# Routed x and h turned by DMA transposes of rows with both half-precision parts, in a decoder layer with mixture of experts

## The chip, the cores and the metric

The kernel runs on one core of a Trainium2 chip. The metric is the device time of one execution in microseconds; lower is better. PE is TensorE, DVE is VectorE, ACT is ScalarE, POOL is GpSimd, SP is SyncE, which here only issues DMAs.

## The reference, cut to what matters

```
x = x + attn(layernorm(x))            # RWKV time mix (t) and channel mix (c)
x = x + xattn(layernorm(x), ctx)      # a WKV scan with ctx as values (d)
x = x + ffn(layernorm(x))             # mixture of experts

def ffn(x):                           # 2048 tokens, H=256, I=640
    scores = sigmoid(x @ w_router.T)            # 8 experts
    w, i = top_k(scores, 2);  w = w / sum(w)
    out  = sum over the 2 chosen experts e of w_e * down_e(silu(gate_e(x)) * up_e(x))
    out += sum over 2 shared experts of down_j(silu(gate_j(x)) * up_j(x))
```

x and ctx are (16, 128, 256) in f32. The reference computes every expert for every token; the kernel computes the chosen ones alone.

## The kernel before, in words

**Items.** The 2048 tokens are eight items of two sequences (256 tokens). For each item four parts run one after another: t and c (the attention block), d (the scan), and e (the two shared experts, five steps of e_g, e_u and e_down). Parts of several items are interleaved. The order is written out for each engine as a long list of calls (`t_k(0); t_v(0); ...`), and so are SP's queue of DMAs and, in the table BANK, which of four PSUM banks a step takes. An engine works through its list in order and waits at semaphores; whatever stands behind a waiting step waits with it.

**Weights.** Expert weights come as f32 pieces (load_raw), are split into a high and a low half-precision part (p_hi on ACT, L607; p_lo on DVE, L715) and for the eight routed experts stored in DRAM (store_pair) and loaded again as W (load_weights). Constants come by load_consts (L235 to L237): vec holds the vectors of the layer norms and mixes, rw the router's weights. DVE makes `mixes` of them (L693 to L700) before t_stats(0).

**x of an item for the experts.** d_xf (ACT, L562) normalises x into xf, twice per token (once for each of its two choices), beside a weight and a number of the token. PE turns it (d_xfT, L1139). ACT copies the turned x as f16 (d_xhi, L567) and as f32 (d_xT, L572), DVE makes the low part (d_xlo, L852). e_g and e_u (shared_part, L1163) multiply high·high, low·high and high·low. The f32 copy goes into the router's logits (d_lg, L1143).

**Routing.** For each pair of items: DVE ranks the scores (r_rank, L870), PE counts the tokens ahead of each one by f32 matmuls with a lower triangle and with ones (r_prefix, L1152 to L1161), DVE makes the slots (r_slot, L890) and weights (r_w, L904), and POOL scatters the rows of 258 f32 (256 of x, weight, token) into `rows` in DRAM with eight indirect DMAs (r_scatter, L405 to L418). `rows` has been zeroed by DMAs (zero_rows, L289). d_xf of the next items waits until the scatter has read xf.

**Routed blocks.** After the last scatter first_x (L296) loads the first two blocks. 39 blocks of 128 rows follow, each of one expert:

- SP: load_x (L281 to L287) loads the block's rows as m_x, 128 x 258 f32.
- PE: turn_x (L1209) turns m_x in two f32 pieces into PSUM; gate_up (L1230) has 18 matmuls, into three banks; turn_h (L1240) turns m_h in five pieces; down (L1248) has 15 matmuls, one block behind gate_up. `step` (L1255) sets the order: turn_h(b-1), gate_up(b), turn_x(b+1), down(b-1).
- ACT: x_high (L610) and h_high (L625) copy from PSUM to f16; silu (L617).
- DVE: x_low (L961) makes the low part and copies weight and token; gate (L970); h_low (L979); take_y (L983) multiplies the down result with the weight into m_y.
- POOL: add_to_out (L420) copies the token numbers (m_to, L424) and adds m_y to `out` by an indirect DMA (L426). Each waits until the one before has landed (semaphore acc_out), since two blocks can hold the same token.

Of the kernel before, what the change touches and what calls it, by code (L numbers as in the profile page):

```python
# [42 lines left out]
ROW = H + 2  # L43
W_COL, ID_COL = H, H + 1
# [15 lines left out]
VECS = ["ln1_g", "ln1_b", "ln2_g", "ln2_b", "tm_mk", "tm_mv", "tm_mr", "cm_mk", "cm_mr", "tm_first", "w", "u"]  # L60
SEMS = """waited_dve waited_pool consts x_in xres_in ctx_in memset ident neg_first pool_consts zero_cols w_row mixes
# [11 lines left out]
def build(nc, x, ctx, vecs, attn_w, expert_w, router_w, out):  # L73
    with ExitStack() as held:
# [3 lines left out]
        S["b_in"] = [held.enter_context(nc.semaphore(f"b_in{k}")) for k in range(2)]  # L78
# [3 lines left out]
        rows = nc.dram_tensor("rows", [E_R * CAPACITY, ROW], F32).ap()  # L82
# [5 lines left out]
        def kept(name, shape, dt=F32):  # L88
# [12 lines left out]
        lower, ones = kept("r_lower", [P, P]), kept("r_ones", [P, P])  # L101
# [3 lines left out]
        ids0 = kept("r_ids0", [P, PAIR_TILES, TOPK])  # L105
# [3 lines left out]
        block_w, block_to = kept("block_w", [P, BLOCKS]), kept("block_to", [P, BLOCKS], U32)  # L109
        Ws = kept("Ws", [P, E_S, 2, EXPERT_COLS], F16)  # L110
        x3 = [kept(f"x3_{k}", tokmaj) for k in range(2)]
        xhi = [kept(f"xhi_{k}", [P, HC * TOK], F16) for k in range(2)]
        xlo = [kept(f"xlo_{k}", [P, HC * TOK], F16) for k in range(2)]
        G = dict(
            sg=[kept(f"g_sg{k}", [P, 2 * TOK]) for k in range(2)], h=[kept(f"g_h{k}", [P, 2 * TOK]) for k in range(2)],
            hi=[kept(f"g_hi{k}", [P, 2 * TOK], F16) for k in range(2)], lo=[kept(f"g_lo{k}", [P, 2 * TOK], F16) for k in range(2)])
        xf = kept("xf", [P, PAIR_TILES, TOPK, ROW])
# [6 lines left out]
            rank=kept("r_rank", four), sel=kept("r_sel", four), pick=kept("r_pick", [P, TOPK, PAIR_TILES, E_R]),  # L124
# [3 lines left out]
        with ExitStack() as early:  # L128
            zeros = sb(early, "zeros", [P, PAIR_TILES * ROW])
        tables = dict(le=kept("q_le", [P, BLOCKS, E_R]), lq=kept("q_lq", [P, 2, BLOCKS, E_R]))  # L130
        kept("rest_of_zeros", [P, PAIR_TILES * ROW - 3 * BLOCKS * E_R])
        before_staging = nc.sbuf_bytes_remaining
        with ExitStack() as staging:
# [3 lines left out]
        M = dict(  # L137
            x=[kept(f"m_x{k}", [P, ROW]) for k in range(2)], xhi=kept("m_xhi", [P, H], F16), xlo=kept("m_xlo", [P, H], F16),
            sg=kept("m_sg", [P, INNER]), h=kept("m_h", [P, INNER]), hhi=kept("m_hhi", [P, INNER], F16),
            hlo=kept("m_hlo", [P, INNER], F16), y=[kept(f"m_y{k}", [P, H]) for k in range(2)],  # L140
            to=[kept(f"m_to{k}", [P, 1], U32) for k in range(2)])
# [87 lines left out]
        def _(sp):  # L229
# [66 lines left out]
            def first_x():  # L296
                sp.wait_ge(S["r_route"], 2)
                sp.wait_ge(S["r_scattered"], 16 * TOPK * PAIR_TILES * ROUTES)
                sp.wait_ge(S["zeroed"], 16 * E_R * ROUTES)
                load_x(0, 0)  # L300
                load_x(1, 1)

            load_x_item(0); load_attention(1); load_ctx(0); load_attention(0); load_residual_x(0); load_attention(2)
            load_raw(0)(0); load_raw(1)(0); load_consts(); zero_rows(6)(0); zero_rows(0)(0); zero_rows(2)(0); zero_rows(5)(0)
            zero_rows(7)(0); zero_rows(3)(0); zero_rows(1)(0); zero_rows(4)(0); load_x_item(1); load_raw(2)(0); load_raw(3)(0)
            zero_rows(6)(1); zero_rows(0)(1); load_residual_x(1); zero_rows(2)(1); zero_rows(5)(1); zero_rows(7)(1)
            zero_rows(3)(1); zero_rows(1)(1); zero_rows(4)(1); load_x_item(2); load_raw(0)(1); zero_rows(6)(2); load_raw(1)(1)
            zero_rows(0)(2); zero_rows(2)(2); zero_rows(5)(2); zero_rows(7)(2); zero_rows(3)(2); zero_rows(1)(2); zero_rows(4)(2)
            load_residual_x(2); load_x_item(3); zero_rows(6)(3); load_ctx(1); load_raw(2)(1); zero_rows(0)(3); zero_rows(2)(3)
            zero_rows(5)(3); zero_rows(7)(3); load_raw(3)(1); zero_rows(3)(3); zero_rows(1)(3); zero_rows(4)(3); load_x_item(4)  # L310
            load_raw(0)(2); load_residual_x(3); load_raw(1)(2); load_ctx(2); load_x_item(5); load_residual_x(4); load_raw(2)(2)
            store_pair(0)(2); load_raw(3)(2); store_pair(1)(2); load_raw(0)(3); store_pair(2)(2); load_raw(1)(3); store_pair(3)(2)
            load_ctx(3); load_x_item(6); store_base(0); load_raw(2)(3); store_pair(0)(3); load_raw(0)(4); store_pair(2)(3)
            load_raw(3)(3); store_pair(1)(3); load_residual_x(5); load_raw(2)(4); store_pair(0)(4); load_raw(1)(4)
# [17 lines left out]
        def _(pool):  # L332
# [1024 lines left out]
```

## Time and profile before

| what | value |
|---|---|
| median of 3 runs | 711.24 us (709.25 to 712.35) |
| the profiled execution, its own time | 711.27 us |
| its span, first to last instruction | 709.5 us |
| mean granted clock of TensorE | 0.957 |
| PE busy | 614.6 us (87%) |
| DVE, ACT, POOL busy | 436.6 (62%), 400.6 (56%), 188.6 (27%) |
| items, to the first gate | 0 to 469.89 us |
| routed blocks | 469.89 to 709.5 us |

The profile is one execution on the chip. Busy times count instructions of an engine; register, semaphore and DMA-issuing instructions are not counted. The chain of waits goes back from the last instruction, at each step to what released it. The windows view cuts the span into stretches and gives each engine's busy time in it. L with a number is the line in the program.

### The profile page before, as it was taken

Reading aid. Unit: us, or ns where it says so; the run is one execution under the profiler, and the core shown is the slowest. Engines: PE = TensorE matmul, PEld = TensorE weight load, DVE = VectorE, ACT = ScalarE, POOL = GpSimd, SP = SyncE. Lnnn points to the kernel's source line nnn. Section 1 sums busy time; section 2 is a strip of 40 time slices with the busy share of each in tenths; the row PEclk is TensorE's granted clock in tenths of the full one; section 3 lists DMA queues with packets and bytes.
Section 4 is the critical chain, followed back from the end, with each engine's and each line's share of the span. In section 5 each row is a group of like instructions: output and inputs, shape, how many; then the busy total and the mean of one; then the engine's idle time right before and its main releaser. Section 6 shows DMA issues by size and latency. Waiting matters only on the chain.

```text
span 709.5 us, 13690 instructions
## 1 busy us (share of the span) xinstructions
PE 614.6 (87%) x4120; PEld 492.6 (69%) x4121; DVE 436.6 (62%) x860; ACT 400.6 (56%) x701; POOL 188.6 (27%) x293
## 2 busy tenths in 40 slices
PE   0458659899999999999998788969999999999991
PEld 0336448778888888888887577736777766677770
DVE  0243494687888986976978787724555545555550
ACT  0545688997879877879496556213333333333330
POOL 0221122145252142320124201401223233322322
PEclk9979659999999999999999999989999999999997
DMA  9585373014265323674926945821332222233221
GB/s 334 212 297 181 141 229 136 32 60 127 68 204 183 101 71 91 222 207 158 347 59 198 378 195 204 288 66 38 49 50 45 45 46 50 46 47 50 45 31 23
DMA packets 39391, 94.98 MB, mean 134 GB/s; under 512 B 4400, under 2 KB 22576, under 8 KB 38960
## 3 DMA queue, kind: packets, MB, share of 16 engines
q1 hardware_dynamic: 32192, 85.01, 35.7%
q0 software_dynamic: 7152, 9.34, 8.0%
q8 instruction: 30, 0.49, 0.3%
q14 instruction: 17, 0.14, 0.1%
HBM read 50.26 MB, written 44.07 MB: 133 GB/s over the span
## 4 chain that ended last, share of the span: by engine, by line
PE 77%; issue 5%; DMA 4%; DVE 4%; POOL 4%; ACT 3%; SPq 1%; POOLq 0%; ACTq 0%; DVEq 0%
PE psum L1072 14%; PE psum L1169 12%; PE psum L1079 10%; PE psum L1220 9%; PE psum L1222 9%; PE psum L1221 9%; PE psum L1203 6%; PE psum L1245 3%; POOL rows L417 2%; PE psum L1066 2%; DMA rw<-router_w 2%; DMA rows<-xf,r_ix 1%; PE psum L1215 1%; DMA out<-m_y,m_to 1%; PE psum L1148 1%
## 5 line engine op out<-in xcount | busy, mean ns | idle before, releaser
L1169 PE MATMUL psum<-xhi,Ws 128*128 128x256 f16 x640 | 114.1, 274 | 9.3 <-DVE g_h L945 6.0
L1169 PE MATMUL psum<-xlo,Ws 128*128 128x256 f16 x320 | 87.8, 274 | 0.0
L1220 PE MATMUL psum<-W,m_xhi 128*128 x234 | 81.4, 348 | 1.1 <-DVE m_xlo L965 1.1
L1221 PE MATMUL psum<-W,m_xhi 128*128 x234 | 81.4, 348 | 0.0
L1222 PE MATMUL psum<-W,m_xlo 128*128 x234 | 81.4, 348 | 0.0
L426 POOL DMA_INDIRECT out<-m_y,m_to x39 | 61.1, 1566 | 70.3 <-DVE m_y L988 68.7
L1169 PEld LDWEIGHTS psum<-xhi,Ws 128*128 128x128 f16 x640 | 63.2, 99 | 18.7 <-issue 10.8
L630 ACT ACTIVATE m_hhi<-psum 128x640 f16<-128x640 f32 x39 | 27.5, 705 | 69.2 <-PE psum L1245 69.2
L1072 PE MATMUL psum<-c_mk_,aw_c 128*128 128x256 f32 x256 | 63.9, 398 | 3.0 <-issue 2.8
L981 DVE TENSOR_TENSOR m_hlo<-psum,m_hhi 128x640 f16<-128x640 f32 x39 | 32.2, 825 | 47.8 <-ACT m_hhi L630 47.8
L417 POOL DMA_INDIRECT rows<-xf,r_ix x32 | 40.1, 1254 | 74.7 <-DVE xf L907 49.3
L1079 PE MATMUL psum<-aw_c,c_st_ 128*128 128x256 f32 x256 | 57.9, 380 | 0.7 <-ACT c_st_ L526 0.7
L1203 PE MATMUL psum<-Ws,g_hi 128*128 128x256 f16 x320 | 54.6, 273 | 3.7 <-DVE g_lo L953 3.7
L1072 PEld LDWEIGHTS psum<-c_mk_,aw_c 128*128 128x128 f32 x256 | 49.7, 201 | 10.6 <-issue 3.9
L1220 PE MATMUL psum<-W,m_hhi 128*128 x195 | 53.2, 273 | 1.7 <-DVE m_hlo L981 1.7
L1221 PE MATMUL psum<-W,m_hhi 128*128 x195 | 53.2, 273 | 0.0
L1222 PE MATMUL psum<-W,m_hlo 128*128 x195 | 53.2, 273 | 0.0
L1079 PEld LDWEIGHTS psum<-aw_c,c_st_ 128*128 128x128 f32 x256 | 47.8, 190 | 7.2 <-ACT c_st_ L526 1.1
L975 DVE TENSOR_TENSOR m_h<-m_sg,psum 128x512 f32<-128x512 f32 x39 | 26.8, 687 | 40.4 <-PE psum L1222 40.4
L1203 PE MATMUL psum<-Ws,g_lo 128*128 128x256 f16 x160 | 43.6, 273 | 0.0
L623 ACT ACTIVATE m_sg<-psum 128x128 f32<-128x128 f32 x39 | 10.8, 278 | 54.0 <-PE psum L1222 54.0
L1220 PEld LDWEIGHTS psum<-W,m_xhi 128*128 128x128 f16 x234 | 23.1, 99 | 21.8 <-issue 4.0
(219 smaller groups left out, 1385.1 us busy)
## 6 DMA issues: line engine op xcount, KB each, us to landing
raw<-expert_w SPq DMA_DIRECT2D x40, 480.0 KB, 4.3
rows<-zeros SPq DMA_DIRECT2D x32, 516.0 KB, 7.6
pairs<-pair SPq DMA_DIRECT2D x32, 480.0 KB, 5.3
W<-pairs SPq DMA_DIRECT2D x8, 1920.0 KB, 11.0
m_x<-rows SPq DMA_DIRECT2D x39, 129.0 KB, 2.1
xin<-x SPq DMA_DIRECT2D x8, 256.0 KB, 3.3
ctxin<-ctx SPq DMA_DIRECT2D x8, 256.0 KB, 5.5
xres<-x SPq DMA_DIRECT2D x8, 256.0 KB, 3.1
```

Of the source, the lines that this page charges most:

```text
L417: g.indirect_dma_start(out=rows, out_offset=bass.IndirectOffsetOnAxis(ap=R["ix"][q % 2][:, j, m:m + 1], axis=0), in_=xf[:, m, j, :], in_of ...
L426: g.indirect_dma_start(out=out, out_offset=bass.IndirectOffsetOnAxis(ap=M["to"][k][:], axis=0), in_=M["y"][k][:], in_offset=None, compute_ ...
L630: act_fn(M["hhi"][:], pH, ACT.Identity).then_inc(S["b_hhi"], 1)
L975: v.tensor_tensor(M["h"][:, 0:512], M["sg"][:, 0:512], pU, ALU.mult).then_inc(S["b_h"], 1)
L981: v.tensor_tensor(M["hlo"][:], pH, M["hhi"][:], ALU.subtract).then_inc(S["b_hlo"], 1)
L1072: last = pe.matmul(ps[:, m * TOK:(m + 1) * TOK], w[:, c, o * P:(o + 1) * P], src[:, c, :], start=(c == 0), stop=(c == HC - 1))
L1079: last = pe.matmul(ps[:, n * H:(n + 1) * H], src[:, c, n * P:(n + 1) * P], w[:, c, :], start=(c == 0), stop=(c == inputs - 1))
L1169: last = pe.matmul(ps[:, m * TOK:(m + 1) * TOK], Ws[:, s, part, at:at + P], rhs[:, c * TOK:(c + 1) * TOK], start=(c == 0 and part == 0 and ...
L1203: last = pe.matmul(pE[:, n * H:(n + 1) * H], h[u % 2][:, a], Ws[:, s, part, at:at + H], start=(p == 0 and m == 0 and n == 0 and h is G["hi ...
L1220: pe.matmul(ps, x_of(0, c), w_of(0, c), start=(c == 0), stop=False)
L1221: pe.matmul(ps, x_of(0, c), w_of(1, c), start=False, stop=False)
L1222: last = pe.matmul(ps, x_of(1, c), w_of(0, c), start=False, stop=(c == inputs - 1))
```

## The change

- **Rows in half precision.** A row in DRAM holds 256 high and 256 low parts of x in f16, and at each end 16 elements for weight and token, 544 in all. Each token's two rows are one tile (xrow) sent from two offsets, so that weight and token of choice 0 stand at one end and those of choice 1 at the other, with zeros opposite; the sum of the ends is the pair. d_xf now writes an own tile xf, d_high (ACT) and d_low (DVE) write its parts into xrow.
- **Shared x.** turn_shared_x(i) on SP turns xrow by two DMA transposes into xs, which e_g and e_u read. d_xhi and d_xlo go. Logits still come from PE's f32 turn.
- **Routed x and h.** load_x is a DMA transpose of 128 x 512 f16 (128 KB) and a DMA of the ends (128 x 2 x 2 f32). turn_h is a DMA transpose of 128 x 1280 f16 (320 KB) on SP. PE's turns, x_high and x_low go; h_high and h_low read m_h in SBUF.
- **Down two blocks behind**: down(b-2) stands behind gate_up(b). PSUM for gate and up is doubled; m_y, m_sum and m_to have three buffers. DVE sums the ends and makes m_to (row_ends_of), which waits for acc_out.
- **Prefix sums in f16**: r_lower, r_ones and r_sel.
- **Vectors first**: vec is the first DMA; rw has a semaphore of its own; mix_constants comes behind t_stats(0). All lists of calls and BANK are new.

```
-                sp.dma_start(rw[:], router_w).then_inc(S["consts"], 16)
+            def load_router():
+                sp.dma_start(rw[:], router_w).then_inc(S["router_in"], 16)
+            def turn_shared_x(i):
+                sp.wait_ge(S["d_low"], i + 1)
+                after(sp, S["e_u"], i - 1, E_STEPS)
+                for n in range(NS):
+                    sp.dma_start_transpose(xs[i % 2][:, :, n, :], xrow[:, i % 2 * NS + n, X_AT:X_AT + 2 * H]).then_inc(S["shared_x"][i % 2], 16)
...
             def load_x(b, k):
-                    sp.wait_ge(S["b_xT"], b - 1)
-                    sp.wait_ge(S["b_to"], b - 1)
-                    sp.wait_ge(S["b_w"], b - 1)
+                    wait_apart(sp, (S["b_gu"], (b - 1) * 3), (S["b_sum"], b - 1))
...
-                sp.dma_start(M["x"][k][:], rows[bass.ds(at * P, P), :]).then_inc(S["b_in"][k], 16)
+                sp.dma_start_transpose(M["x"][k][:], rows[bass.ds(at * P, P), X_AT:X_AT + 2 * H]).then_inc(S["b_in"][k], 16)
+                sp.dma_start(M["ends"][k][:], row_ends[bass.ds(at * P, P)]).then_inc(S["b_ends"][k], 16)
+
+            def turn_h(b, k):
+                waits = [(S["b_hlo"], b + 1)]
+                if not isinstance(b, int) or b > 1:
+                    waits.append((S["b_down"], b - 1))
+                wait_apart(sp, *waits)
+                sp.dma_start_transpose(M["hT"][k][:], M["parts"][k][:].rearrange("p a h -> p (a h)")).then_inc(S["b_hT"][k], 16)
...
             def add_to_out(b, third):
...
+                    pool.wait_ge(S["b_y"], b + 1)
+                    wait_apart(pool, (S["acc_out"], b * 16))
...
+            def row_ends_of(b, k, third):
+                n = 16 * (b // 2 + 1) if isinstance(b, int) else 8 * (b - k) + 16
+                dve.wait_ge(S["b_ends"][k], n)
+                if not isinstance(b, int) or b > 2:
+                    dve.wait_ge(S["acc_out"], (b - 2) * 16)
+                    dve.wait_ge(S["b_y"], b - 2)
+                v.tensor_tensor(M["sum"][third][:], M["ends"][k][:, 0, :], M["ends"][k][:, 1, :], ALU.add).then_inc(S["b_sum"], 1)
+                wait_apart(dve, (S["b_sum"], b + 1))
+                v.scalar_tensor_tensor(M["to"][third][:], M["sum"][third][:, 1:2], block_ok[:, bass.ds(b, 1)],
+                                       block_spare[:, bass.ds(b, 1)], ALU.mult, ALU.add).then_inc(S["b_to"], 1)
...
+                    gate(b, k)
+                    row_ends_of(b, k, third)
+                    take_y(b - 2, k, (third + 1) % 3)
+                    h_low(b, k)
```

The first places of SP's queue, before (xin and xres are x of an item, raw expert weights, aw the attention's weights):

```order
L241 DMA xin<-x 128x512
L233 DMA aw_c<-attn_w 128x2560
L249 DMA ctxin<-ctx 128x512
L233 DMA aw_t<-attn_w 128x2048
L245 DMA xres<-x 128x512
L233 DMA aw_c<-attn_w 128x2048
L254 DMA raw<-expert_w 128x960 x2
L236 DMA vec<-vecs 128x24
L237 DMA rw<-router_w 128x16
```

and now:

```order
L244 DMA vec<-vecs 128x24
L270 DMA raw<-expert_w 128x960
L257 DMA xin<-x 128x512
L247 DMA rw<-router_w 128x16
L241 DMA aw_t<-attn_w 128x2048
L270 DMA raw<-expert_w 128x960 [waits p_lo1]
L257 DMA xin<-x 128x512 [waits t_xn]
L261 DMA xres<-x 128x512
L241 DMA aw_c<-attn_w 128x2048
```

vec moved from ninth to first; a piece of raw weights waits for p_lo ahead of item 1's x, xres and aw_c.

One block of the routed loop on DVE, before (m_hlo is the low part of h, m_sg the silu, b_down says that PE's down is done):

```order
L981 TENSOR_TENSOR m_hlo<-psum,m_hhi 128x640 [waits b_hhi]
L973 ISA [waits b_hT]
L974 ISA [waits b_silu]
L975 TENSOR_TENSOR m_h<-m_sg,psum 128x512 [waits b_gu]
...
L977 TENSOR_TENSOR m_h<-m_sg,psum 128x128 [waits b_silu]
...
L965 TENSOR_TENSOR m_xlo<-psum,m_xhi 128x256 [waits b_gu]
...
L966 COPY block_w<-m_x 128x1
...
L967 SCALAR_TENSOR_TENSOR block_to<-m_x,block_ok,block_spare 128x1
...
L217 ISA [waits b_w,b_down]
L988 ISA [waits acc_out]
L988 TENSOR_SCALAR m_y<-psum,block_w 128x256
```

and now (m_parts holds both parts of h):

```order
L1008 ISA [waits b_hlo,b_hhi]
L1009 ISA [waits b_silu]
L1010 TENSOR_TENSOR m_h<-m_sg,psum 128x512 [waits b_gu]
...
L1012 TENSOR_TENSOR m_h<-m_sg,psum 128x128 [waits b_silu]
...
L999 TENSOR_TENSOR m_sum<-m_ends 128x2 [waits b_y,acc_out]
...
L1001 ISA [waits b_sum]
L1001 SCALAR_TENSOR_TENSOR m_to<-m_sum,block_ok,block_spare 128x1
L1020 TENSOR_SCALAR m_y<-psum,m_sum 128x256 [waits b_down]
L1016 TENSOR_TENSOR m_parts<-m_h,m_parts 128x640 [waits b_hhi]
```

The wait for acc_out moved from m_y to m_sum, which stands ahead of m_y. Before, m_y of block b-2 waited for the accumulation of block b-4 (two buffers); now m_sum of block b waits for that of block b-3, and m_y of block b-2 comes behind it. On SP one block of the loop now has two DMAs of rows and the turn of h behind them:

```order
L300 ISA [waits b_gu,b_sum]
L300 TENSOR_LOAD block_rows
...
L301 DMA_TRANSPOSE m_x<-rows 128x4x128
...
L302 DMA m_ends<-rows 128x2x2
L225 REGISTER_ALU [waits b_hlo]
L309 DMA_TRANSPOSE m_hT<-m_parts 128x10x128 [waits b_down]
```

where before there was one DMA, m_x, behind b_w, b_to and b_xT.

## Rows read from the trace of the kernel before

**Rows 1.** The page: its head, and part 1, busy us (share of span) of engines.

```profile
span 709.5 us, 13690 instructions
PE 614.6 (87%) x4120; PEld 492.6 (69%) x4121; DVE 436.6 (62%) x860; ACT 400.6 (56%) x701; POOL 188.6 (27%) x293
```

**Rows 2.** Windows: stretch, length, busy us of PE, PEld, DVE, ACT, POOL, clock, DMA, GB/s.

```profile
25.00:145.00 120.00, 88.46 (x360) 71.94 (x360) 62.23 (x109) 85.13 (x154) 23.97 (x55) 0.84 0.46 161
145.00:376.00 231.00, 227.11 (x1589) 200.43 (x1588) 188.61 (x325) 189.92 (x318) 66.88 (x105) 0.99 0.46 145
376.00:470.00 94.00, 74.92 (x612) 63.66 (x612) 70.48 (x131) 45.59 (x70) 24.52 (x29) 0.97 0.68 245
470.00:475.00 5.00, 5.00 (x13) 1.79 (x13) 0.00 (x0) 0.60 (x1) 0.18 (x1) 0.50 0.10 26
475.00:702.00 227.00, 218.05 (x1547) 154.06 (x1545) 111.97 (x270) 75.58 (x154) 66.74 (x77) 1.00 0.28 44
505.64:511.28 5.64, 5.64 (x42) 3.99 (x41) 2.89 (x7) 1.97 (x4) 1.75 (x2) 1.00 0.31 47
```

**Rows 3.** The chain that ended last, 679.9 to 692 us: start us, us, what.

```profile
680.07 0.55 PE psum L1245 x5
...
683.86 0.22 PE psum L1215 x2
...
685.72 0.55 PE psum L1245 x5
```

**Rows 4.** Waits: engine, line, waited for: us in total, times, longest.

```profile
POOL m_to L424 <- DMA out<-m_y,m_to: 94.7, 38, 3.6
```

**Rows 5.** Timeline of DVE and POOL, 470 to 515 and 685 to 709.5 us.

```profile
487.57 0.48 DVE L988 TENSOR_SCALAR m_y<-psum,block_w 128x256 f32<-128x256 f32 x1
488.86 1.62 POOL L426 DMA_INDIRECT out<-m_y,m_to  x1 [18.66 <-DVE m_y L988]
...
701.84 1.56 POOL L426 DMA_INDIRECT out<-m_y,m_to  x1 [0.82 <-POOL m_to L424]
```

**Rows 6.** Groups by line and form: busy us, mean ns | idle before, and releasers.

```profile
L426 POOL DMA_INDIRECT out<-m_y,m_to x39 | 61.1, 1566 | 70.3 <-DVE m_y L988 68.7 <-POOL m_to L424 1.7
L988 DVE TENSOR_SCALAR m_y<-psum,block_w 128x256 f32<-128x256 f32 x39 | 18.9, 484 | 6.8 <-DMA out<-m_y,m_to 2.8 <-PE psum L1222 0.8 <-issue 0.2
L967 DVE SCALAR_TENSOR_TENSOR block_to<-m_x,block_ok,block_spare 128x1 f32 x34 | 7.1, 209 | 0.0
L966 DVE COPY block_w<-m_x 128x1 f32 x34 | 4.9, 143 | 0.0
```

**Rows 7.** The chain that ended last, 0 to 25 us.

```profile
5.31 11.82 DMA rw<-router_w
...
18.44 0.67 DVE t_st L704 x2
...
23.66 1.09 PE psum L1066 x4
```

**Rows 8.** DMA issues: count, KB each, median us from issue to landing.

```profile
m_x<-rows SPq DMA_DIRECT2D x39, 129.0 KB, 2.1
xin<-x SPq DMA_DIRECT2D x8, 256.0 KB, 3.3
...
out<-m_y,m_to POOLq DMA_INDIRECT x39, 3.8
```

**Rows 9.** The chain that ended last, 340 to 476 us.

```profile
391.29 6.33 DMA rows<-xf,r_ix
...
447.20 0.91 PE psum L1160 x8
...
469.89 0.60 PE psum L1220
```

**Rows 10.** DMA queues, 520 to 680 us: packets, MB, share of 16 engines.

```profile
q0 software_dynamic: 4130, 3.76, 20.7%
q1 hardware_dynamic: 4032, 3.70, 8.6%
```

More of the change, by code:

```diff
@@ L136, in build @@
             staged = before_staging - nc.sbuf_bytes_remaining
[L137 to L141, printed above, removed]
+        M |= dict(
+            x=[kept(f"m_x{k}", [P, 2 * HC, P], F16) for k in range(2)], sg=kept("m_sg", [P, INNER]),
+            parts=[kept(f"m_parts{k}", [P, 2, INNER], F16) for k in range(2)], hT=[kept(f"m_hT{k}", [P, 2 * IC, P], F16) for k in range(2)],
+            ends=[kept(f"m_ends{k}", [P, 2, 2]) for k in range(2)], sum=[kept(f"m_sum{k}", [P, 2]) for k in range(3)],
+            to=[kept(f"m_to{k}", [P, 1], U32) for k in range(3)])
         rest_of_staging = staged - (before_staging - nc.sbuf_bytes_remaining)
@@ L305, in _ @@
[L305 to L308, printed above, removed]
@@ new lines, in _ @@
+            store_pair(1)(9); load_raw(0)(9); store_pair(2)(8); load_weights(5); turn_shared_x(7); load_weights(6)
+            store_pair(3)(9); load_raw(2)(9); store_pair(0)(9); store_base(6); store_pair(2)(9); first_x(); load_weights(7)
+            store_base(7)
+            for b in range(GROUPS_FROM):
+                load_x(b + 2, b % 2)
+                turn_h(b, b % 2)
+            with sp.Fori(0, GROUPS - 1) as group:
+                for k in range(UNROLL):
+                    b = group * UNROLL + GROUPS_FROM + k
+                    load_x(b + 2, (GROUPS_FROM + k) % 2)
+                    turn_h(b, (GROUPS_FROM + k) % 2)
@@ L329, in _ @@
+            for b in range(BLOCKS - UNROLL, BLOCKS):
+                if b + 2 < BLOCKS:
+                    load_x(b + 2, b % 2)
+                turn_h(b, b % 2)
             sp.wait_ge(S["acc_out"], 16 * BLOCKS)
@@ L1022, in _ @@
-            e_lo(2)(6); e_lo(3)(6); e_h(4)(6); e_lo(4)(6); p_lo(3)(9); d_xlo(7); r_nl(7); e_base(6); r_rank(3); e_h(0)(7)
-            e_h(1)(7); r_slot(3); e_lo(0)(7); r_w(3); e_h(2)(7); e_lo(1)(7); blocks_of_experts(); e_h(3)(7); e_lo(2)(7); e_h(4)(7)
-            e_lo(3)(7); e_lo(4)(7); e_base(7)
-            x_low(0, 0)
-            gate(0)
-            x_low(1, 1)
-            h_low(0)
-            gate(1)
-            x_low(2, 0)
-            for b in range(2, 4):
-                h_low(b - 1)
-                gate(b)
-                x_low(b + 1, 1 - b % 2)
-                take_y(b - 2, b % 2)
@@ L1036, in _ @@
[L1036 to L1049 removed]
+                v.tensor_tensor(M["parts"][k][:, 1, :], M["h"][:], M["parts"][k][:, 0, :], ALU.subtract).then_inc(S["b_hlo"], 1)
@@ new lines, in _ @@
+            e_lo(2)(6); d_low(7); e_h(4)(6); p_lo(3)(9); r_nl(7); e_lo(3)(6); p_lo(0)(9); r_rank(3); e_lo(4)(6); r_slot(3)
+            e_base(6); r_w(3); blocks_of_experts(); e_h(0)(7); e_h(1)(7); e_lo(0)(7); e_h(2)(7); e_lo(1)(7); p_lo(2)(9)
+            e_lo(2)(7); e_h(3)(7); e_lo(3)(7); e_h(4)(7); e_lo(4)(7); e_base(7)
+            for b in range(GROUPS_FROM):
+                gate(b, b % 2)
+                row_ends_of(b, b % 2, b % 3)
+                if b >= 2:
+                    take_y(b - 2, b % 2, (b - 2) % 3)
+                h_low(b, b % 2)
@@ L1296, in _ @@
-            e_down(4)(5); e_u(2)(6); e_g(4)(6); e_u(3)(6); d_yT(7); e_down(0)(6); e_u(4)(6); e_down(1)(6); e_down(2)(6)
-            e_down(3)(6); d_xfT(7); e_down(4)(6); d_lg(7); e_g(0)(7); e_g(1)(7); e_u(0)(7); e_g(2)(7); e_u(1)(7); r_prefix(3)
-            e_u(2)(7); e_g(3)(7); e_down(0)(7); e_u(3)(7); e_g(4)(7); e_down(1)(7); e_u(4)(7); e_down(2)(7); e_down(3)(7)
-            e_down(4)(7)
+                w = {0: routed(at)}
+                for j in range(UNROLL):
+                    ahead = [j + 1] * (j < UNROLL - 1) + [-2, -1] * (j == 0)
+                    read = gate_up(at + j, (GROUPS_FROM + j) % 2, w[j], [at + a for a in ahead])
+                    w |= dict(zip(ahead, read))
+                    down(at + j - 2, (GROUPS_FROM + j) % 2, w[j - 2])
@@ L1310, in _ @@
             pe.wait_ge(S["b_weights"][1], 16)
-            with pe.Fori(late, groups - 1) as group:
+            with pe.Fori(late, GROUPS - 1) as group:
                 group_of_blocks(group)
-            last = group_of_blocks(groups - 1)
-            turn_h(BLOCKS - 1)
-            down(BLOCKS - 1, (BLOCKS - 1) % 2, last)
+            for b, w in zip(range(BLOCKS - 2, BLOCKS), group_of_blocks(GROUPS - 1)):
+                down(b, b % 2, w)
 def kernel(**inputs):
```

573 lines of the change are left out of this document (267 added, 306 removed).

## The prediction

> **What bounds the kernel now.** I read the page's head first: one core, a span of 709.5 us, TensorE (PE) busy in 614.6 us of it [rows 1]. A share over the whole span mixes stages, so I cut it with the windows view [rows 2]. Three stretches matter, and one, 145 to 376 us, is full (227.11 of 231). From 25 to 145 us PE is busy 88.46 of 120 us, so 31.5 us are idle there. From 376 to 470 us it is busy 74.92 of 94, 19.1 idle. From 475 to 702 us, the routed blocks, it is busy 218.05 of 227. One block of that stage, 505.64 to 511.28, shows 5.64 of 5.64 us busy with a DMA share of 0.31: there PE sets the pace, and the 39 blocks cost 5.64 us each. The chain of waits over two late blocks [rows 3] shows what a block is made of: five pieces of L1245 (h turned) take 0.55 us, two of L1215 (x turned) 0.22, and from one h to the next is 685.72 - 680.07 = 5.65 us. So 0.77 us of a block is turning, and 4.88 us is matmuls.
>
> Beside PE a second thing has the same length. The accumulating DMAs into out run one after another: POOL waits 94.7 us in 38 times for the one before to land [rows 4], 2.49 us each, and its own DMA instruction takes 1.57 us [rows 6]: 4.06 us. The timeline [rows 5] shows 0.81 us between the end of m_y (487.57 + 0.48) and the start of that instruction (488.86), and 0.82 where m_to alone came ahead. 4.06 + 0.82 = 4.88: today it fits inside 5.64, with 0.76 to spare.
>
> **The change, term by term.** The sums are against the profiled execution, 711.27 us, which is the median of the three runs to 0.03; about 1.8 us of it lie around the span. 0.5% is 3.6 us, about what a measurement of this kernel can tell from no change.
>
> (a) *Vectors first.* The chain at the start [rows 7] runs through the constants: their DMA lands at 5.31 + 11.82 = 17.13, the statistics start at 18.44, and PE's first matmul is at 23.66, 5.2 us later. After the change vec is the first DMA, x the third, and mix_constants comes behind t_stats(0), so x decides. Its DMA takes 3.3 us in the median [rows 8]; behind two others I let it land at 6. PE then starts at about 11.5 in place of 23.66. **-12**, between 0 (the vectors were not what t needed) and -14.
>
> (b) *New order of the items.* t(0) and t(1) now run ahead of c(0), and only what the items need is loaded early. What it can win is the idle time of 25 to 145 us, 31.5 [rows 2], where the granted clock is also only 0.84. I take half, **-15**, between 0 and -25.
>
> (c) *Prefix sums in f16.* Eight f32 pieces of L1160 take 0.91 us in the chain [rows 9]; a route has sixteen such, 1.8 us, and four routes 7.3. In f16 each matmul is one piece and not two, so half goes. One route is on the path for certain, some of the others are. **-3**, between -1 and -5.
>
> (d) *End of the items.* 19.1 us of PE idle lie between 376 and 470 [rows 2]. In the chain [rows 9], 6.33 us from 391.29 are a scatter that reads xf and so holds back the next item's d_xf; after, d_xf writes a tile of its own and only d_high waits. r_prefix(3) is earlier in PE's order, ahead of item 7's shared work, so the last scatter and first_x are covered by it, and the gate no longer starts after an idle stretch at clock 0.50 (470 to 475 us, [rows 2]). **-8**, between 0 and -15.
>
> (e) *Shared x turned by DMA.* d_xhi and d_xlo go; a pair of transposes per item comes, behind d_low and, on SP, behind whatever is ahead. If no item had other PE work beside it, eight times 2.1 us (the landing of m_x, 128 KB [rows 8]) would be 17; the order puts other matmuls there for most. **+2**, between 0 and +17. The 16 normalisations that ACT no longer does are hidden: PE is the engine waited for.
>
> (f) *Routed blocks.* PE loses both turns and has 4.88 us per block left. But the order of DVE changes. Now it does gate(b), row_ends_of(b), take_y(b-2), h_low(b); and row_ends_of(b) waits until acc_out shows block b-3 landed, because m_sum and m_to have three buffers. take_y(b-2) stands behind it on the same engine. So acc(b-3) landing releases row_ends_of(b), that releases take_y(b-2), and that releases acc(b-2): one block per turn of a closed loop. Its length from rows: 4.06 (issue and landing, [rows 4, 6]) + 0.14 and 0.21 for the two small vector instructions (L966 and L967 are the nearest rows [rows 6]) + 0.48 for m_y [rows 6] + 0.82 from m_y to POOL's start [rows 5] = 5.71. With 0.1 for the added semaphore steps I take **5.8 us per block**. Lower end: if issue to landing is the median 3.8 [rows 8], 5.45. If also the 0.82 were gone, 4.63, and PE's 4.88 decides. Upper end, from the queues [rows 10]: q1 moves 4032 packets in 8.6% of 16 x 160 us, 55 ns each; q0, the accumulations, takes 20.7%, that is 33 us of 160 for 28 blocks, 1.18 us per block. x and h are 128 + 320 KB; if a transpose moved them in pieces of 256 bytes at 55 ns, 1,792 of them on 16 engines are 6.1 us, the ends in 8-byte runs (256) add 0.9, with 1.18 it is 8.2 us per block. At the rate of m_x in that queue (129 KB in 0.49 us) they would be 1.7 us. I take it to be nearer this end, so the DMA engines do not set the pace.
>
> From the first gate to the end: the pipeline fills in three gate_up of 3.25 us, a down of 1.63, m_y and the 0.82, 12.7 us; then 36 turns; then two accumulations with no row_ends_of before them, 4.88 each; landing 3.8 and an end of 3.9 (the last accumulation starts at 701.84 of 709.5 [rows 5]). That is 30.2 + 36P. Before, 709.5 - 469.89 = 239.6 [rows 9]. P = 5.8 gives 239.0: **0**. P = 5.45 gives -13, 4.88 gives -34, 8.2 gives +86. The longer way of a block (down two behind) costs one more block's fill, which is in the 12.7. Dropping x_high, x_low and PSUM reads frees ACT and DVE, which are not the bound: 1.97 and 2.89 us busy of 5.64 [rows 2].
>
> Sum: -12 - 15 - 3 - 8 + 2 + 0 = -36. **Forecast 675 us.** The gain comes from the first 470 us, none from the turns that leave PE.
>
> **Rivals.** *PE stays the pace.* If the loop is shorter than 4.88 (0.82 was POOL preparing while it waited), (f) gives -34: 642 us, 635 to 655. For it: the 0.82 appears in both kinds of rows, so a part may not depend on m_y. Against: it stands behind m_y in the plain case too.
>
> *The transposes pace the blocks* (the slower side). If moving x and h by DMA takes longer than the loop, h of block b lands late, down(b) two blocks on waits, and PE stands. At the upper end, 8.2 us per block, 30.2 + 36 x 8.2 = 325 against 239.6: 711 - 36 + 86 = 761 us. It turns slower from P = 6.8 us on, where 36P takes back the 36 gained; range 684 to 780. For it: no transpose by DMA is in the trace, and if it moves small pieces, each may cost the 55 ns that a packet of q1 costs now with some 900 bytes in it (3.70 MB in 4032 [rows 10]). Against: q1 is busy only 8.6%, and the added wait has about 6 us of slack.
> The Trainium skill, "VectorE: DVE Perf Modes", section "The three transpose paths", speaks against the change: it gives 390 ns for a half-precision 128x128 turn on TensorE and 1309 ns through the DMA crossbar, and no run here shows the second; fourteen such per block, one after another, would be an estimate of 18.3 us and a total near 1,125 us.
>
> *The items give nothing.* SP runs its queue in order. turn_shared_x(i) waits there for d_low(i), with raw weights, x, and stores queued behind it; load_raw(3)(0) waits early for p_lo with x of item 1, xres and aw_c behind. If these heads block what PE needs next, (a) to (d) are spent again on waits: 711, 700 to 720. For it: weights still come through the same queue, and DMA share in 376 to 470 is 0.68 already. Against: from 145 to 376 us, with raw weights and stores in that queue too, PE hardly stood [rows 2].
>
> **How the numbers follow.** Forecast (655 to 705) 0.60; PE as pace 0.11; transposes as pace 0.14; items give nothing 0.15. Of the transposes' 0.14, 0.03 lie between 684 and 707, 0.01 within 0.5%, 0.10 slower. Of the last, 0.04 faster, 0.06 same, 0.05 slower. Faster 0.60 + 0.11 + 0.04 + 0.03 = 0.78, same 0.07, slower 0.15. The range 645 to 716 leaves out half of the PE case, 0.03 of the last, and 0.10 of the transposes: 0.18.
>
> **What would show it.** Right: in the changed profile the accumulations start 5.8 us apart; DVE's m_sum waits for the DMA into out, and POOL's DMA waits for m_y; PE is some 84% busy in the routed stage (4.88 of 5.8); the first matmul is near 11.5 us and the first gate near 434. Wrong in (f): accumulations 4.9 apart with PE full, or m_hT as what PE's down waits for. Wrong in (a) to (d): a first gate at 460 or later, with waits on xs or on SP's loads ahead of e_g.

## The result, and the profile after

| | before | after |
|---|---|---|
| median | 711.3 us | 691.3 us (689.27 to 694.29, 4 runs) |
| ratio to before, 95% interval | | 0.9735 [0.9702, 0.9768] |
| span of the profiled execution | 709.5 us | 691.4 us |
| first matmul of PE | 23.66 us | 11.77 us |
| first gate of a routed block | 469.89 us | 434.34 us |
| first gate to the end | 239.6 us | 257.1 us |

The kernel became 20 us faster, inside the range, on the side that was forecast; 675 had been forecast. The two stages went opposite ways: in the profiled executions, which lie 18 us apart, the items became 35.5 us shorter, the routed blocks 17.5 us longer. Two of the four runs of e3_w7_later below, the profiled one among them, were slow, at a lower granted clock; its median is that of the other two.

The windows view of the kernel after (stretch, length, then busy us of PE, PEld, DVE, ACT, POOL, clock, DMA share, GB/s) cuts it at the landmarks of [rows 2]:

```profile
11.77:133.00 121.23, 98.94 (x470) 81.39 (x471) 75.21 (x128) 98.68 (x176) 32.91 (x71) 0.92 0.63 236
133.00:340.00 207.00, 202.82 (x1405) 177.90 (x1402) 170.41 (x307) 164.43 (x277) 56.09 (x92) 1.00 0.46 140
340.00:434.34 94.34, 83.07 (x656) 70.22 (x657) 74.98 (x127) 48.97 (x71) 26.41 (x29) 0.93 0.83 272
434.34:455.20 20.86, 15.13 (x75) 7.87 (x75) 6.66 (x16) 4.82 (x9) 0.00 (x1) 0.84 0.79 157
455.20:673.87 218.67, 188.07 (x1197) 117.47 (x1197) 87.73 (x217) 57.98 (x108) 55.97 (x36) 0.98 0.61 97
```

PE's idle time in the early stretch is 22.3 us (121.23 - 98.94) where it was 31.8 from the first matmul to 145 us, in the late one 11.3 where it was 19.1. The last two lines are new: 20.9 us pass from the first gate to the first accumulation, and in the 218.67 us of the next 36 blocks PE is 86% busy, where it was 96%. From 455.20 to 673.87 the accumulations start 218.67 / 36 = 6.07 us apart.

The waits (us in total, times, longest) name who sets that pace. [Rows 4] had POOL waiting for landings; now DVE does, and POOL waits for DVE:

```profile
POOL out L466 <- DVE m_y L1020: 191.9, 37, 29.2
DVE m_sum L999 <- DMA out<-m_y,m_to: 93.9, 36, 3.8
PE psum L1231 <- issue: 16.8, 18, 2.2
PE psum L1231 <- DMA m_x<-rows: 15.5, 15, 5.7
PE psum L1231 <- DMA m_hT<-m_parts: 7.5, 4, 4.9
```

One turn of it in the chain of waits (start us, us, what):

```profile
522.51 3.81 DMA out<-m_y,m_to
...
526.35 0.17 DVE m_sum L999
...
526.77 0.14 DVE m_to L1001
526.91 0.48 DVE m_y L1020
...
528.32 4.45 DMA out<-m_y,m_to
```

528.32 - 522.51 = 5.81 us: issue and landing 3.81, m_sum 0.17, 0.25 to m_to, m_to 0.14, m_y 0.48, 0.93 to POOL's start, and 0.03 ahead of m_sum. No matmul stands in it. It is the closed loop of term (f), and its length was forecast as 5.8. In 35 of the 36 turns the time from a landing to the next start is nearly the same, 1.86 to 2.07 us; in one it is 2.78, because m_y waits 0.69 us for PE. The landings, read one by one from the trace, differ more: 3.78 to 5.21 us, 4.06 in the mean. A long turn (6.76 us) has the same steps behind a longer landing:

```profile
667.11 4.76 DMA out<-m_y,m_to
...
671.90 0.17 DVE m_sum L999
...
672.46 0.48 DVE m_y L1020
...
673.87 4.50 DMA out<-m_y,m_to
```

### The profile page after: what moved, and what is told of

Read it like the earlier page. It is cut to its first block, busy times and chain, and to the rows that moved or that the text cites. A ratio compares the mean times of both kernels' runs of the same rounds, so it can differ in the third digit from the quotient of the medians.

```text
span 691.4 us, 12766 instructions
## 1 busy us (share of the span) xinstructions
PE 591.4 (86%) x3815; PEld 457.1 (66%) x3816; DVE 420.0 (61%) x821; ACT 379.4 (55%) x646; POOL 181.5 (26%) x257
## 4 chain that ended last, share of the span: by engine, by line
PE 49%; DMA 25%; issue 9%; DVE 7%; ACT 6%; SPq 1%; POOL 1%; POOLq 1%; DVEq 0%; ACTq 0%
DMA out<-m_y,m_to 21%; PE psum L1197 14%; PE psum L1102 12%; PE psum L1095 12%; PE psum L1223 6%; DVE m_y L1020 2%; PE psum L1089 2%; DMA xs<-xrow 2%; DMA m_x<-rows 1%; DVE m_to L1001 1%; PE psum L1231 1%; SPq L253 1%; DVE m_sum L999 1%; PE psum L1233 1%; PE psum L1232 1%
## 5 line engine op out<-in xcount | busy, mean ns | idle before, releaser
L1197 PE MATMUL psum<-xs,Ws 128*128 128x256 f16 x960 | 117.3, 280 | 4.6 <-ACT g_sg L629 2.1
L1231 PE MATMUL psum<-W,m_x 128*128 x234 | 82.8, 354 | 33.3 <-issue 16.8
L1197 PEld LDWEIGHTS psum<-xs,Ws 128*128 128x128 f16 x960 | 95.8, 100 | 21.5 <-issue 2.9
L1233 PE MATMUL psum<-W,m_x 128*128 x234 | 82.4, 352 | 0.0
L1232 PE MATMUL psum<-W,m_x 128*128 x234 | 82.3, 352 | 0.0
L1231 PEld LDWEIGHTS psum<-W,m_x 128*128 128x128 f16 x234 | 23.2, 99 | 68.4 <-issue 52.7
L655 ACT ACTIVATE m_sg<-psum 128x512 f32<-128x512 f32 x39 | 23.3, 597 | 73.5 <-PE psum L1233 73.5
L999 DVE TENSOR_TENSOR m_sum<-m_ends 128x2 f32<-128x2 f32 x39 | 6.3, 160 | 93.9 <-DMA out<-m_y,m_to 93.9
L1095 PE MATMUL psum<-c_mk_,aw_c 128*128 128x256 f32 x256 | 60.4, 381 | 2.0 <-DVE g_h L977 1.2
L1231 PE MATMUL psum<-W,m_hT 128*128 x195 | 54.3, 279 | 7.5 <-DMA m_hT<-m_parts 7.5
L456 POOL DMA_INDIRECT rows<-xrow,r_ix x32 | 38.7, 1211 | 63.9 <-DVE xrow L939 46.9
L1232 PE MATMUL psum<-W,m_hT 128*128 x195 | 54.3, 278 | 0.0
L1233 PE MATMUL psum<-W,m_hT 128*128 x195 | 54.2, 278 | 0.0
L663 ACT ACTIVATE m_parts<-m_h 128x640 f16<-128x640 f32 x39 | 28.7, 736 | 25.7 <-DVE m_h L1012 25.7
```

Source lines behind the costliest of these rows:

```text
L456: g.indirect_dma_start(out=row_steps, out_offset=bass.IndirectOffsetOnAxis(ap=R["ix"][q % 2][:, j, m:m + 1], axis=0), in_=sent[:, m, j * E ...
L655: act_fn(M["sg"][:, 0:512], pG[k], ACT.Silu).then_inc(S["b_silu"], 1)
L663: act_fn(M["parts"][k][:, 0, :], M["h"][:], ACT.Identity).then_inc(S["b_hhi"], 1)
L1095: last = pe.matmul(ps[:, m * TOK:(m + 1) * TOK], w[:, c, o * P:(o + 1) * P], src[:, c, :], start=(c == 0), stop=(c == HC - 1))
L1197: last = pe.matmul(ps[:, m * TOK:(m + 1) * TOK], Ws[:, s, part, at:at + P], x_part[c], start=(c == 0 and part == 0 and x_part is high), st ...
L1231: pe.matmul(ps, x_of(0, c), w_of(0, c), start=(c == 0), stop=False)
```

## The experiments

In all of them the accumulations' spacing is the mean of 36, from the first accumulation on. "Landing" is the median from issue to landing of the accumulations, in the DMA issues.

| run | median us | ratio to before | first gate to first accumulation | spacing (median) | landing |
|---|---|---|---|---|---|
| the change | 691.3 | 0.9735 [0.9702, 0.9768] | 20.9 | 6.07 (5.91) | 3.9 |
| e1_y_first | 673.6 | 0.9483 [0.9429, 0.9537] | 20.2 | 5.61 (5.36) | 4.5 |
| e2_y_first_split | 697.0 | 0.9800 [0.9756, 0.9844] | 18.8 | 6.24 (6.14) | 5.3 |
| e3_w7_later | 687.2 | 0.9679 [0.9614, 0.9744] | 14.2 | | |
| e4_before_vec_first | 695.6 | 0.9794 [0.9761, 0.9826] | | | |
| e5_small_turn | 664.6 | 0.9374 [0.9324, 0.9425] | 18.8 | 5.34 (5.20) | 4.4 |
| e6_turn_twice | 718.3 | 1.0104 [1.0073, 1.0134] | 18.9 | 6.80 (6.47) | 4.3 |
| e7_w7_pieces | 673.9 | 0.9493 [0.9458, 0.9529] | 14.2 | 5.73 (5.59) | 4.6 |
| e8_six_buffers | 673.9 | 0.9485 [0.9445, 0.9525] | 20.5 | 5.53 (5.22) | 4.1 |
| e9_reads_apart | 673.1 | 0.9482 [0.9444, 0.9520] | 20.4 | 5.55 (5.51) | 4.6 |
| e10_after_reads | 687.4 | 0.9676 [0.9622, 0.9730] | 20.3 | 5.97 (5.88) | 3.9 |
| e11_all_three | 670.2 | 0.9442 [0.9384, 0.9500] | 14.2 | 5.62 (5.49) | 4.5 |
| e12_all_four | 666.4 | 0.9372 [0.9356, 0.9389] | 14.3 | 5.46 (5.31) | 4.4 |

**Open the loop.** m_y goes ahead of the wait:

```
-                    row_ends_of(b, k, third)
                     take_y(b - 2, k, (third + 1) % 3)
+                    row_ends_of(b, k, third)
                     h_low(b, k)
```

> The changed kernel with take_y(b-2) ahead of row_ends_of(b) on DVE, nothing else. Theory (the closed loop from one landing over m_sum and m_y to the next accumulation sets the 6.07 us per block): with m_y ahead of the wait the loop takes in two blocks, so PE (4.88) or the accumulations' own chain (4.6 to 5.3 in the last two, which had no m_sum ahead) decide: 5.1 us per block, 36 x 0.95 = 34 us less, about 657 us (648 to 668). Rival (the DMA transposes pace the blocks, and m_sum only waits because everything is late): nothing changes, 685 to 693 us, and the accumulations stay about 6 us apart.

18 us came off by exchanging two calls, so the loop is shown; the rival would have left 685 or more. Half of the 34 us that were expected came. In the waits of this run DVE's wait for landings fell from 93.9 us to:

```profile
DVE m_sum L999 <- DMA out<-m_y,m_to: 20.2, 24, 2.0
```

But the spacing is 5.61 and not 5.1: something else is at 5.4 to 5.6.

**Take x's load out of the loop too.** In load_x, SP waits only for gate_up ahead of the turn of x, and for m_sum ahead of the ends:

```
-                    wait_apart(sp, (S["b_gu"], (b - 1) * 3), (S["b_sum"], b - 1))
+                    wait_apart(sp, (S["b_gu"], (b - 1) * 3))
...
+                    wait_apart(sp, (S["b_sum"], b - 1))
                 sp.dma_start(M["ends"][k][:], row_ends[bass.ds(at * P, P)]).then_inc(S["b_ends"][k], 16)
```

> As e1_y_first, and on SP the turn of x waits only for gate_up; the wait for m_sum stands ahead of the load of the ends. Theory: m_x no longer hangs on a landing (one chain of 1.05 us on SP, 2.7 us of landing and a gate_up); with the loop opened by the order on DVE it has about 0.3 us of slack in a block of 4.9, so this is 0 to 6 us below e1_y_first. Rival (loads of x pace): more than 10 us below e1_y_first.

Both were wrong: it is 23 us slower than e1_y_first. The chain of waits is landings, one after another:

```profile
557.68 5.24 DMA out<-m_y,m_to
...
563.70 5.46 DMA out<-m_y,m_to
...
569.99 5.62 DMA out<-m_y,m_to
```

Only the moments at which x's turn, the ends' load and, behind them on SP, h's turn start were changed, and an accumulation lands in 5.3 us in place of 4.5. So the landing depends on what is started beside it, and x's wait for m_sum, a guard of a buffer, had been of use for that. From a landing to the next start it is 0.79 us where nothing else delays it (the median of both runs, and ahead of the last two accumulations of the changed kernel). So the accumulations' own chain is 5.33 + 0.79 = 6.12 us here (spacing's median 6.14) and 4.46 + 0.79 = 5.25 in e1_y_first (5.36). Here it paces every turn: all 36 accumulations start within 1 us behind a landing. In e1_y_first 27 do; the other nine come up to 3.7 us behind it, so something else paces those.

**How much of it is h's volume.** Two opposite edits of e1_y_first. In e5_small_turn:

```
-                sp.dma_start_transpose(M["hT"][k][:], M["parts"][k][:].rearrange("p a h -> p (a h)")).then_inc(S["b_hT"][k], 16)
+                sp.dma_start_transpose(M["hT"][k][:, 0:2, :], M["parts"][k][:].rearrange("p a h -> p (a h)")[:, 0:2 * P]).then_inc(S["b_hT"][k], 16)
```

and in e6_turn_twice, with every wait for b_hT counting 32 per block in place of 16:

```
-                sp.dma_start_transpose(M["hT"][k][:], M["parts"][k][:].rearrange("p a h -> p (a h)")).then_inc(S["b_hT"][k], 16)
+                for turned in (M["hT"][k], M["again"][k]):
+                    sp.dma_start_transpose(turned[:], M["parts"][k][:].rearrange("p a h -> p (a h)")).then_inc(S["b_hT"][k], 16)
```

> As e1_y_first (m_y ahead of m_sum), with the turn of h cut to its first 256 of 1,280 columns: 64 KB in place of 320 KB; down reads these two turned tiles over and over, so TensorE's work is the same and the output is not the reference's (four fifths of h are left out of down). Theory (in e1_y_first the accumulations' own chain sets 5.61 us per block, because their landing, 4.5 us in the median against 3.9 in the changed kernel, shares the DMA engines with the transposes): landing back to 4.0 or below, 4.9 to 5.1 us per block, 674 - 36 x 0.6 = 652 us (646 to 658). Rival (5.61 is PE's stalls or the chain's fixed cost, whatever the transposes move): 668 to 677 us.

> As e1_y_first, with h turned twice, the second time into a tile that nobody reads; down waits for both. It adds 320 KB per block. Theory (shared DMA engines): x and h now take 2.56 us of the sixteen per block, of which h is about 1.8; another 1.8 makes accumulations land a microsecond or more later: 6.6 to 7.5 us per block, 710 to 742 us. Rival (the chain's length is fixed): 672 to 682 us.

A fifth of h's volume saved 9 us (0.27 us per block), where 22 had been expected; twice the volume cost 45 us (1.19 per block). So the time does hang on h's turn. The way it does was expected wrongly. The landing hardly moved (4.4 and 4.3 us). With the second turn only 9 of 36 accumulations start within 1 us behind a landing, and PE waits for x and for the turned tiles (waits of TensorE):

```profile
PE psum L1233 <- DMA m_x<-rows: 27.2, 24, 4.2
PE psum L1233 <- issue: 17.2, 16, 2.7
PE psum L1233 <- DMA rest_of_g<-m_parts: 15.1, 13, 5.2
```

where e1_y_first had 8.4 us for x and 6.5 for h's tiles. That is the rival of the prediction, transposes as the pace, brought about by doubling them: with two turns of h per block it decides, with one not yet. Whether it is their bytes was not separated: the second turn also holds SP's queue for 1.5 us per block at its issue (in the median), with the next x behind it. And 5.2 us remain with a fifth of h, of which 4.4 + 0.79 is the accumulations' chain. What makes a landing 4.4 there and 3.9 in the changed kernel, x's turn alone or the moment at which it starts, was not separated.

**The last expert's weights.** load_weights(7) stands behind first_x in SP's queue. e3_w7_later moves it behind the third block's turn of h; e7_w7_pieces, on e1_y_first, loads it in six pieces behind blocks 3 to 8:

```
-            store_pair(3)(9); load_raw(2)(9); store_pair(0)(9); store_base(6); store_pair(2)(9); first_x(); load_weights(7)
+            store_pair(3)(9); load_raw(2)(9); store_pair(0)(9); store_base(6); store_pair(2)(9); first_x()
...
+                if b >= GROUPS_FROM:
+                    at, n = (b - GROUPS_FROM) * (EXPERT_COLS // UNROLL), EXPERT_COLS // UNROLL
+                    sp.dma_start(W[:, E_R - 1, :, at:at + n], pairs_dram[:, :, (E_R - 1) * EXPERT_COLS + at:(E_R - 1) * EXPERT_COLS + at + n]).then_inc(S["b_weights"][1], 16)
```

> The changed kernel with the load of the last expert's weights (1,920 KB) moved from behind first_x to behind the third block's turn of h. Theory (the first accumulation starts 20.9 us after the first gate in place of 12.7, because x and h of the first blocks land behind those weights): 14 us, given back in part later where the weights collide with other turns: 686 us (683 to 690). Rival (the fill is long because the path of a block through two turns is long by itself, and PE is at half clock): 690 to 692 us.

> As e1_y_first, with the last expert's weights loaded in six pieces of 320 KB behind the turns of h of blocks 3 to 8 in place of one of 1,920 KB behind first_x. Theory (the 20 us from the first gate to the first accumulation contain 6 us in which x and h of the first blocks wait behind those weights, and pieces cost little each): 14 us to the first accumulation, 1 or 2 us given back: 669 us (666 to 672). Rival (as with e3_w7_later, what is won is lost again): 672 to 677 us.

The chain of the changed kernel shows the cost that was looked for, x of block 2 behind the weights:

```profile
434.34 0.39 PE psum L1231
...
439.28 7.28 DMA m_x<-rows
446.69 0.61 PE psum L1231
...
455.20 5.21 DMA out<-m_y,m_to
```

x lands in 7.28 us where 2.7 is usual, and PE, which stood 5.68 us for it, comes back at half clock (0.50 from 446.6 to 450.5 us). Both edits bring the first accumulation to 14.2 us after the first gate, so the 6 us are the weights. e7_w7_pieces did not move the total: the spacing rose from 5.61 to 5.73 us, 4 us in 36, so most of it was lost again behind the start. For e3_w7_later it stays open: 687.2 us is 4 below the change and inside its forecast, but the two intervals overlap.

**The block table's reads.** The first block of a group of six reads three entries for TensorE in a row. The timeline of PE in the changed kernel:

```profile
597.73 0.38 PE L1233 MATMUL psum<-W,m_x 128*128 x1
600.22 0.39 PE L1231 MATMUL psum<-W,m_x 128*128 x1 [2.11 <-issue]
...
601.39 0.63 PE L1233 MATMUL psum<-W,m_x 128*128 x1
```

PE stands for 2.11 us waiting for nothing that the profile shows, and then its matmuls slow down. From 460 to 675 us it stands so 16 times, 15.2 us in all; in the kernel before, from 475 to 700 us, never. The windows of the same place: the clock is 1.00 ahead of the pause, 0.62 in the mean of the 4.15 us behind it, between full and half clock.

```profile
596.64:598.11 1.47, 1.46 (x6) 0.57 (x6) 0.00 (x0) 0.00 (x0) 0.00 (x0) 1.00 1.15 160
600.22:604.37 4.15, 4.15 (x18) 2.55 (x19) 0.99 (x3) 0.59 (x2) 1.55 (x1) 0.62 0.66 108
```

The edit puts one read behind each of the first two parts of gate_up and the third behind down:

```
-                    if at == 0:
-                        read = [routed(e) for e in entries]
+                    read += [routed(e) for e in entries[len(read):len(read) + 1]]
...
-                    ahead = [j + 1] * (j < UNROLL - 1) + [-2, -1] * (j == 0)
+                    ahead = [j + 1] * (j < UNROLL - 1) + [-2] * (j == 0)
...
+                    if j == 0:
+                        w[-1] = routed(at - 1)
```

> As e1_y_first, with TensorE's reads of the block table at the start of a group of six blocks (expert of the next block and of the two before) one behind each part of gate_up and one behind down, in place of three in a row behind the first part. Theory (in the changed kernel the turn at a group's start is 6.5 to 7 us and the others 5.8 to 5.9: TensorE stands 2.1 us in these reads, now that it no longer runs behind its queue, and then runs at half clock for 3 us): the slow turns of e1_y_first, one in six of 6.2 to 7 us, go to 5.3: about 7 us less, 666 us (662 to 670). Rival (the slow turns come from the DMAs): no change, 671 to 677 us.

> The changed kernel with the reads of the block table apart as in e9_reads_apart, nothing else (m_y still behind m_sum). Theory (8 us of the 36 turns' 218.7 are what turns at a group's start take above 5.85): 684 us (681 to 688), and the accumulations 5.85 us apart in nearly all turns: the closed loop alone, as forecast. Rival (the slow turns come from the DMAs): 689 to 693 us.

In e10_after_reads the longest such pause is 0.8 us, 29 of the 36 spacings lie within 0.15 us of the median, 5.88, and the total fell by 4 us, about half of what was expected, though inside the range (the two intervals still overlap a little). But the reads are not shown as what makes the turns at a group's start slow. The four slow ones of the change took 7.08, 6.61, 6.44 and 6.74 us; in e10_after_reads the same turns take 7.16, 6.35, 7.00 and 5.99. Nor are the 8 us of its expectation theirs: above 5.85 these four hold 3.5. Only the last, which follows the pause shown above, is the one in which m_y waited for PE; in the others the landing is long, 4.4 to 5.3 us, in both runs. The third of them in e10_after_reads (timeline of POOL):

```profile
525.88 1.55 POOL L466 DMA_INDIRECT out<-m_y,m_to  x1 [4.19 <-DVE m_y L1020]
532.88 1.55 POOL L466 DMA_INDIRECT out<-m_y,m_to  x1 [5.45 <-DVE m_y L1020]
```

In e9_reads_apart spacings above 6.2 us fell from four to one, but the mean only from 5.61 to 5.55 and the total not at all: the time from a landing to the next start fell from 1.07 to 0.92 us in the mean, and longer landings (4.55 to 4.63) took half of it back.

**The start by itself.** In the kernel before, load_consts() moves from ninth to first in SP's queue.

```
-            load_x_item(0); load_attention(1); load_ctx(0); load_attention(0); load_residual_x(0); load_attention(2)
-            load_raw(0)(0); load_raw(1)(0); load_consts(); zero_rows(6)(0); zero_rows(0)(0); zero_rows(2)(0); zero_rows(5)(0)
+            load_consts(); load_x_item(0); load_attention(1); load_ctx(0); load_attention(0); load_residual_x(0); load_attention(2)
+            load_raw(0)(0); load_raw(1)(0); zero_rows(6)(0); zero_rows(0)(0); zero_rows(2)(0); zero_rows(5)(0)
```

> The kernel before with vec and rw moved to the front of SP's queue, nothing else. Theory (the constants were what t waited for, and what is won at the start reaches the end): PE's first matmul at about 13 us in place of 23.7, 700 us (698 to 704). Rival (the early stretch waits for weights and for the order of the items anyway, so the start is given back by 145 us): 707 to 712 us.

PE's first matmul comes at 10.33 us and the first gate at 455.64, 14.25 earlier; the median is 14 us below the runs of before beside it, more than the 7 to 13 that were expected. The start is worth 13 to 14 us and all of it reaches the end.

**Together.** e8_six_buffers takes DVE's remaining waits away, with six buffers of m_sum and m_to; e11 and e12 add the edits up.

```
-            def row_ends_of(b, k, third):
+            def row_ends_of(b, k, sixth):
...
-                    dve.wait_ge(S["acc_out"], (b - 2) * 16)
-                    dve.wait_ge(S["b_y"], b - 2)
+                    dve.wait_ge(S["acc_out"], (b - 5) * 16)
+                    dve.wait_ge(S["b_y"], b - 5)
...
-            def take_y(b, k, third):
+            def take_y(b, k, sixth):
...
+                if not isinstance(b, int) or b > 2:
+                    dve.wait_ge(S["acc_out"], (b - 2) * 16)
```

> As e1_y_first, with six buffers of m_sum and m_to in place of three, so that m_sum waits for the landing of block b-6, and m_y itself for that of block b-5 (three buffers of m_y). Theory (the accumulations' chain sets the pace once the loop is open): DVE no longer waits for a landing, but the time stays, 670 to 676 us. Rival (m_sum's remaining wait, 17.2 us in 21 times, still delays h and x): 656 to 667 us.

> As e9_reads_apart, and with the last expert's weights in six pieces as in e7_w7_pieces. If each is worth what it is alone (7 and 0 us from 673.6): 664 to 668 us; if the pieces' 5.6 us at the start were lost only at the slow turns, 660 to 663.

> e11_all_three with the six buffers of m_sum and m_to of e8_six_buffers. If DVE's wait for landings (22.0 us in e9_reads_apart) still delays h and x of the next blocks, 660 to 666 us. If the accumulations' own chain, with landings stretched by the transposes, is what is left, the same as e11_all_three: 667 to 673 us.

Alone the six buffers gave nothing, as forecast, but not for the reason given: the landings fell to 4.1 us, which with 0.79 would be 4.9 us a turn, and 12 of the 36 accumulations come later than 1 us behind a landing. Five of these are at the start of a group, 2.1 to 3.1 us behind it, where the reads stand. The reads and the pieces of weights together gave 3 us, less than their expected 6 to 10, and the interval overlaps with that of e1_y_first. With the buffers on top it is 666.4 us, clear of e1_y_first: the fastest version that keeps the whole computation, 6.3% below the kernel before and 25 us below the change. In 25 of its 36 turns the next accumulation starts within 1 us behind a landing. Its waits name the landing 15 times and m_to 24 times. The m_to that an accumulation uses was made two blocks earlier, so what is named there is a later block's, which only happened to come last:

```profile
POOL out L469 <- DVE m_to L1004: 110.4, 24, 22.6
POOL out L469 <- DMA out<-m_y,m_to: 56.4, 15, 5.0
```

## Why the prediction was right, and where it was not

*(a) Vectors first*, -12: the chain now runs through x (landing 4.07 us, the statistics at 5.81) and PE starts at 11.77, -11.9.

```profile
1.72 4.07 DMA xin<-x
...
5.81 0.76 DVE t_st L736 x2
...
11.77 1.10 PE psum L1089 x4
```

Alone, in e4_before_vec_first, it is -14.

*(b) to (e), the rest of the items*, -24 together; measured 35.55 - 11.9 = -23.7. By parts: the early idle time fell by 9.5 us, not by 15, so (b) was too large. The late idle time fell by 7.8 (19.1 to 11.3), which is (d)'s 8. PE's busy time up to the first gate fell by 6.6, from 391.47 to 384.83 us; it holds the prefix sums of (c) and the better clock early (0.92 where it was 0.85), which (b) had mentioned without a price. For (e), PE waited for a shared turned x once, 1.6 us. These were read from the profile, not undone one by one; what each alone would give was not tried. The first gate is at 434.34; 434 had been named. That the sum was met to 0.3 us is luck: the 5.5 us that (b) had too much came from PE's busy time.

*(f) Routed blocks*, 0: measured +17.5, and this is the step that failed. Its mechanism was right to the row (m_sum waits for the landing, POOL for m_y, PE 86% busy where 84% had been named), and e1_y_first shows it by cause. Two sizes were off. "The pipeline fills in ... 12.7 us" is 20.9: the sum had counted matmuls at full speed, while x of block 2 stood 7.28 us behind the last expert's weights, which the change had put behind first_x, and PE then ran at half clock. "5.8 us per block" is 5.91 in the median and 6.07 in the mean. Of its two parts, the 4.06 for issue and landing is what the landings took in the mean; the 1.75 behind them is 2.02. 36 x 0.27 = 9.7 us are nearly all of the 9.9 between 36 x 5.8 and 218.67. In the first turn shown above, 0.93 us from m_y to POOL stand where the sum had 0.82, and 0.28 ahead of m_sum and from m_sum to m_to where it had 0.1 for semaphores. That the 4.06 was met is partly luck: the median landing is 3.9, and six turns with landings of 4.5 to 5.2 raise the mean. With the turn behind PE's pause, which the step had not priced, these are the seven turns above 6.2 us; what lengthens those landings was not separated. 8.2 + 9.9 = 18.1 us are the whole difference between 257.1 and the 239.0 of the sum; the tail came out as forecast (17.5 us from the last turn to the end).

*PE stays the pace* (642): wrong for the change. Even with the loop open the accumulations' chain, 5.25 us in e1_y_first, is longer than PE's 4.88.

*Transposes pace the blocks* (761): not here. x lands in 2.7 us and h in 4.0, as the DMA issues and queues of 520 to 660 us show (median us to landing; packets, MB, share of 16 engines):

```profile
m_x<-rows SPq DMA_TRANSPOSE x23, 2.7
m_hT<-m_parts SPq DMA_TRANSPOSE x23, 4.0
q1 hardware_dynamic: 50180, 10.91, 42.0%
q0 software_dynamic: 3322, 3.02, 19.5%
```

42.0% of 16 engines over 140 us and 23 blocks are 2.56 us of all sixteen per block, between the bounds of 1.7 and 7.0. A packet cost 18.7 ns, not the 55 of the upper bound. The Trainium skill's 1309 ns for a 128x128 turn on the crossbar ("VectorE: DVE Perf Modes", section "The three transpose paths") would by the prediction's estimate have been 18.3 us for fourteen in a row; here ten land together in 4.0 us. The warning still stands in part: e6_turn_twice paid 1.19 us for ten more, against 0.55 for the turn of h on PE [rows 3].

*The items give nothing*: wrong, they gave everything.

## What to carry to other kernels

When work leaves the engine that sets the pace, follow each wait of the next longest chain through the order of every engine in it: here one instruction with a wait ahead of another without made a 5.8 us loop out of two parallel chains, and exchanging them was worth about as much as the whole change. Price the new chain beside its neighbours too: a semaphore that looks superfluous can be what keeps two transfers apart, and instructions that were hidden behind a full queue (a table read of TensorE) come to light when the queue runs empty. And look at the first and last microseconds by themselves: 12 of the 35.5 us won in the items came with the 12 KB that were loaded first, and in the kernel before, 20 KB of constants moved to the front were worth 14 by themselves.

## What was not expected of the hardware

A DMA transpose holds SP's queue for 1.2 to 1.4 us at its issue (m_x 1.22, m_hT 1.35 in the median of the changed kernel; 3.66 us for the first turn of h, while the last expert's weights were on their way), against 0.43 for the small ordinary load of the ends:

```profile
439.28 1.35 SPq L301 DMA_TRANSPOSE m_x<-rows  x1
440.83 0.43 SPq L302 DMA_DIRECT2D m_ends<-rows  x1
441.39 3.66 SPq L309 DMA_TRANSPOSE m_hT<-m_parts  x1
```

And an indirect accumulation of 128 rows lands 3.9 us after its issue in the changed kernel, 4.5 in e1_y_first and 5.3 in e2_y_first_split (medians), with the same bytes: only the moments at which the transposes and the accumulations start differ.
